# A vision tower on one core: in the scan stage, the three residual additions of an image move from slots 13, 14 and 15 to slot 14 (one) and slot 15 (two)

**Profile.** The page is one execution under the profiler, slowest core; times in us unless marked ns, Lnnn a source line. Parts: engine busy times, 40 slices in busy tenths (PEclk is TensorE's granted clock), DMA queues, the critical chain, the costliest instruction groups (busy, mean ns, idle before and its releaser), DMA issues. The chain is left out here.

```text
span 2063.1 us, 28840 instructions
## 1 busy us (share of the span) xinstructions
PE 1558.6 (76%) x7185; PEld 585.1 (28%) x7185; DVE 1438.1 (70%) x2196; ACT 1369.1 (66%) x1812; POOL 1015.7 (49%) x696
## 2 busy tenths in 40 slices
PE   6777437777777777776777777774889899889988
PEld 3333112222222222222222222222333333333433
DVE  3343128988898889888988898881466666666566
ACT  3667357776787778777877787771466656666566
POOL 2221138677877787777777877672122112221121
PEclk9999658899999899998999999896799999999999
DMA  4221169999999999999999999992445545445445
GB/s 152 78 78 58 43 152 216 242 241 243 241 245 237 242 240 247 237 247 237 246 236 249 235 246 234 249 239 76 144 150 170 174 164 174 151 164 178 156 149 172
DMA packets 131390, 393.67 MB, mean 191 GB/s; under 512 B 18657, under 2 KB 47873, under 8 KB 131073
## 3 DMA queue, kind: packets, MB, share of 16 engines
q10 hardware_dynamic: 37440, 209.28, 43.6%
q1 hardware_dynamic: 93888, 183.81, 30.0%
HBM read 329.26 MB, written 43.23 MB: 181 GB/s over the span
## 5 line engine op out<-in xcount | busy, mean ns | idle before, releaser
L718 POOL TENSOR_TENSOR cps<-dap,bcs 128x785 f32<-128x785 f32 x256 | 474.7, 1860 | 238.7 <-ACT dap L897 238.7
L1067 DVE TENSOR_TENSOR_SCAN ps<-dap,ps 128x786 f32<-128x786 f32 x256 | 458.9, 1793 | 55.1 <-ACT dap L894 55.0
L814 PE MATMUL ps<-chs,wsb 128*64 128x512 f32 (+1 forms) x1024 | 450.1, 568 | 60.8 <-ACT yall L962 59.3
L820 PE MATMUL ps<-cps,wdel 128*64 128x512 f32 (+1 forms) x1040 | 457.5, 569 | 2.7 <-ACT yall L962 2.7
L894 ACT ACTIVATE dap<-dts,aneg 128x786 f32<-128x786 f32 x257 | 242.8, 945 | 101.7 <-DVE dele L1077 89.7
L751 PE MATMUL ps<-stack,selbc 96*128 96x512 bf16 (+1 forms) x516 | 141.2, 357 | 223.0 <-DVE chs L1082 214.6
L1200 POOL TENSOR_TENSOR xn<-cene,rse 128x294 f32<-128x294 f32 x68 | 50.5, 763 | 509.2 <-ACT rse L1342 509.2
L897 ACT ACTIVATE dap<-dts,aneg 128x786 f32<-128x786 f32 x257 | 241.5, 940 | 58.8 <-POOL cps L718 58.8
L1353 ACT ACTIVATE hid<-ps,wsb 128x588 f32<-128x588 f32 x257 | 188.6, 746 | 136.8 <-PE ps L1266 136.3
L1047 DVE TENSOR_TENSOR ps<-ps,bcs 128x786 f32<-128x786 f32 x257 | 247.6, 963 | 37.9 <-PE ps L751 36.7
L1082 DVE TENSOR_TENSOR chs<-ps,bcs 128x785 f32<-128x785 f32 x256 | 247.7, 968 | 0.0
(11 more groups left out here) (172 smaller groups left out, 2446.2 us busy)
## 6 DMA issues: line engine op xcount, KB each, us to landing
dts<-dts_d ACTq DMA_DIRECT2D x260, 786.0 KB, 10.6
cb<-comb_d SPq DMA_DIRECT2D x264, 294.0 KB, 5.2
stack<-parts SPq DMA_DIRECT2D x204, 98.2 KB, 10.5
dts_d<-dtsb SPq DMA_DIRECT2D x17, 786.0 KB, 10.9
hx<-h_d SPq DMA_DIRECT2D x72, 147.0 KB, 4.9
h_d<-osb SPq DMA_DIRECT2D x102, 98.0 KB, 14.5
xin<-x_dram SPq DMA_DIRECT2D x16, 588.0 KB, 5.5
out_dram<-oute SPq DMA_DIRECT2D x64, 147.0 KB, 3.0
```

Of the source, the lines that this page charges most:

```text
L718: tt(cp[t % 8][:, :], dap[k][:, 1, 0:TC], bcs[par][:, d, 1, 0:TC], ALU.mult)\
L814: return nc.tensor.matmul(ps[0:64, BY + a, 0:size], lhs, ch[t % 2][:, at:at + size], start=(t % NJ == 0), stop=(t % NJ == NJ - 1))
L820: return nc.tensor.matmul(ps[64:128, BY + a, 0:size], wdel[t // QJ % 2][:, 64 * j:64 * j + 64], cp[t % 8][:, at:at + size], start=(j == 0) ...
L1067: nc.vector.tensor_tensor_scan(x, dap[k][:, 0, :], x, 0.0, ALU.mult, ALU.add)\
```

**Starting point.**

| what | value |
|---|---|
| time, median of 3 | 2070.78 us (2068.21 to 2081.85) |
| the profiled execution's own time | 2064.89 us, span 2063.1 us |
| DVE busy over the span | 1438.1 us (70%), 2196 instructions |
| TensorE (PE) matmuls | 1558.6 us (76%) |
| ScalarE (ACT) | 1369.1 us (66%) |
| GpSimd (POOL) | 1015.7 us (49%) |
| mean granted TensorE clock | 0.896 of full speed |

**Computes.**

```python
h = _L0_tok_ref(x, ...)                      # patches -> tokens, three copies side by side (L = 3 x 784)
h = h + _L0_attn_ref(_layernorm(h), ...)     # the scan stage; "h +" is the residual of this case
h = h + _L0_ffn_ref(_layernorm(h), ...)      # eight experts, two per token
# inside _L0_attn_ref, once forwards and once on the flipped sequence:
dA = jnp.exp(dt[..., None] * A)
dBx = dt[..., None] * Bm[:, :, None, :] * xc[..., None]
def step(h, inp):
    a, bx, c = inp
    h = a * h + bx
    y = jnp.einsum('bdn,bn->bd', h, c)
    return (h, y)
...
y = ys.transpose(1, 0, 2) + Dp * xc
y = y * jax.nn.silu(z)
return jnp.einsum('bld,ed->ble', y, out_w)
```

**Modification.** DVE's additions of the residual move one slot later for the first third and the second third; the third one stays in slot 15, behind the second. TensorE's projections stay where they are.

```diff
                         dve.wait_ge(T["y_mm"], tile(n, t - 2))
                         nc.vector.tensor_tensor(ch[k][:, :], x[:, 0:TC], bcs[par][:, d, 1, 0:TC], ALU.mult)\
                             .then_inc(T["ch"], 1)
-                        if t >= 13:
-                            add_residual(n, t - 13)
+                        if t >= TILES - 2:
+                            add_residual(n, t - (TILES - 2))
+                        if t == TILES - 1:
+                            add_residual(n, 2)
             for c in range(3):
                 add_residual(B, c)
```

**Forecast.** DVE was taken to pace the slots of the scan stage. 16 x 1.26 = 20 us at best, lowered to 17 us for the DMA and ScalarE's chores: 2070.8 - 17 is 2054 us, range 2042 to 2068 us.

**After the run.** Faster: a run takes 0.52% less time than it did.

| | before | after |
|---|---|---|
| time, median | 2073.36 us (20 runs, 2067.12 to 2089.16) | 2063.82 us (20 runs, 2052.65 to 2072.62) |
| ratio after / before | | 0.9948, 95% interval 0.9930 to 0.9966 |
| profiled execution, span | 2063.1 us | 2051.8 us |

The changed kernel is 0.5% faster, some 10 us. That is clear of noise and about half of what the moved wait seemed to offer. The two profiled executions took 2064.9 and 2053.6 us, 8 and 10 us under their kernels' medians; their difference, 11.3 us, is close to that of the medians.

A forecast was written before the change was run, and what follows sets the result against it.

The forecast's parts named there:

- The stop and its heir: DVE's 4.1 us stop per image in slot 13 shrinks to about 2.3 us, ahead of the product at L1047.
- The gain in the three slots: Slots 13 to 15: product starts 1.74 us earlier, less the addition's 0.48 us, leaving 1.26 us an image.
- The pair in slot 15: Second and third additions, back to back in slot 15, find projections ended or miss the last by 0.1 to 0.2 us.
- What comes off the gain: In the scan stage, the DMA's small lead and ScalarE's chores in the next image lower 20 us to 17 us.
- the best case: Sixteen images at 1.26 us each give 20 us in the scan stage at best.
- The other side: Late bank release delays third projection and next image's start: 1 us an image more, 2087 us; over 1% slower: 0.05.

**Why the prediction held, and where one step fell short.**

The prediction was 2054 us, 17 us less than before, in a range of 2042 to 2068 us; measured were 2063.8 us, some 10 us less, a ratio of 0.9948.

In what follows an image is one of sixteen, worked through in 16 slots numbered from 0; in each slot DVE scans one tile and then multiplies the input of the next, which TensorE has spread for it, and ScalarE makes two decay rows from what the DMA loads. Behind slots 12, 13 and 14 TensorE also does the three thirds of the output projection, whose results DVE adds to the residual.

**The main cause.** Moved from slot 13 to the end of slot 14, the first third's addition no longer keeps DVE from the scan of that slot, which runs while TensorE works on the projection: slots 13 to 15 of an image went from 16.10 to 14.74 us, 22 us in 16 images. About half of that was given back in other slots, 0.6 us an image. With only the second third's addition moved, the kernel took 2071.2 us against 2073.2, no difference (ratio 1.0001, 0.9967 to 1.0035). What was given back hangs on the full DMA: with the loads of decay rows cut to half, the same change moved the time from 2063.3 to 2012.5 us, 51 us.

**The stop and its heir: right.** The forecast was that DVE's stop of 4.1 us would shrink to one of about 2.3 us ahead of the next product, since its spread input stands behind the same projection. The trace has 2.25 us an image.

**The gain in the three slots: right.** 1.26 us an image was forecast, as 1.74 us less the 0.48 us of the moved addition; 1.36 us came.

**The pair in slot 15: right.** It was to find its projections ended or miss by 0.1 to 0.2 us; slot 15 took 4.46 us, which is the 3.51 us of a plain slot and two additions of 0.48 us.

**What comes off the gain: the term that was mis-sized.** The forecast took 3 us off 20 us for the DMA and ScalarE's chores, because loads landed in 10.6 us and the lead was about 14 us (its 235 to 249 GB/s are 234 to 249 in the page's slices). About 10 us came off. A landing time inside the lead says nothing of how busy the DMA engines are, and the trace of the kernel before has that number: the 16 engines were busy for a share of 1.02 at 242 GB/s (packets that start in a stretch are counted whole, so the share can pass 1). An image moved 242 GB/s x 68.2 us = 16.5 MB, so every microsecond saved asks for a higher rate than the engines were giving. They gave 244 GB/s after. ScalarE's wait for late decay rows went from 10.9 to 93.6 us in the stage (from 360 to 1370 us), above all in slots 14 and 15 and slot 0 of the next image; that the old stop of 4 us used to let the loads catch up there is how I read it. In its place ScalarE's wait for DVE ahead of the same rows fell from 78.6 to 13.1 us, so its waits grew by 17 us and not by 83, and DVE's waits for decay rows outside slot 13 didn't grow (55 and 54 us in the stage). What grew, by 10 us, is DVE's wait for the inputs that TensorE spreads, in slots 2, 7 and 10. The full DMA takes the gain back by way of TensorE, as the part on the clock below tells.

The Trainium skill, in "DMA: Bandwidth & Descriptors", section "Where 436 GB/s comes from", puts the limit for transfers between HBM and SBUF at about 358 GB/s. This trace doesn't agree for this mix of packets (131,073 of 131,390 are under 8 KB, and some go within SBUF): over the stage the engines are at share 1.02 with 242 to 244 GB/s, and at 0.86 with 205 GB/s when the loads were cut to three quarters, so the measurement decides. Nor is 244 a fixed ceiling here: over 2.6 us with the same share the rate was 306 GB/s, in the last line shown in this part.

**What the forecast didn't see: TensorE's clock.** In the old order with half loads TensorE stopped on average 1.17 us in slot 14, 0.59 us in slot 15 and 2.16 us in slot 1, and then did the sums and the next image's convolution in slots 1 and 2 mostly at a granted clock of 0.50 (the 1.2 GHz level); the convolution's matmuls took 725 ns in the mean, and slot 2, in which DVE waits for what stands behind them, took 5.27 us. In the new order it stopped for nothing in slots 14 and 15, and 2.6 us in slot 1; the clock stayed at 1.00 (2.4 GHz) there, the matmuls took 492 ns, and slot 2 took 3.61 us. With half loads the start of the next image thus gave 1.66 us, more than the 1.29 us of slots 13 to 15. The Trainium skill, in "TensorE: Matmul & The Clock Gate", section "Part 1: The HAM clock gate", says that the slow clock is the default and that activity releases it. The two traces agree in direction: the order in which TensorE stopped for less kept 1.00.

With whole loads this second gain came through in four images (65.0 to 66.1 us in place of 68). In five others the clock was 1.00 in slots 1 and 2 but 0.55 to 0.57 in slots 4 to 6, where it is 0.85 before, and slots 7 and 10 took 6.5 to 6.7 and 4.6 to 4.7 us in place of about 5.5 and 3.7 to 4.4. In the remaining five (past the first image) ScalarE was late with its first decay rows, by 3.35 us of waiting for the DMA in the one below; its copies out of PSUM came late behind that, TensorE stood 1.57 us for them in slot 1 and fell to 0.55 for the convolution. Over the stage the mean clock didn't rise: it was 0.89 before and 0.88 after from 360 to 1300 us, against 0.89 and 0.92 with half loads. Here is that image of the changed kernel with whole loads (L894 is a decay row, L814 a sum, L764 the convolution, L751 the spread input, L1047 DVE's product behind it):

```profile
435.92 0.95 ACT L894 ACTIVATE dap<-dts,aneg 128x786 f32<-128x786 f32 x1 [3.35 <-DMA dts<-dts_d]
...
440.29 0.64 PE L814 MATMUL ps<-chs,wsb 128*64 128x512 f32 x1 [1.57 <-ACT yall L962]
...
442.36 1.06 PE L764 MATMUL ps<-hf,wconv 128*64 128x512 f32 x1
...
445.33 0.98 DVE L1047 TENSOR_TENSOR ps<-ps,bcs 128x786 f32<-128x786 f32 x1 [1.97 <-PE ps L751]
```

and its stretch with the convolution (busy us of PE, PEld, DVE, ACT and POOL, granted clock, DMA share, GB/s):

```profile
442.00:444.60 2.60, 2.60 (x12) 0.87 (x8) 1.36 (x1) 1.65 (x2) 2.07 (x2) 0.55 1.03 306
```

A control for what the clock does to slot 2 stands in the old order with half loads: the one image whose clock was 1.00 in slots 1 and 2 has a slot 2 of 3.88 us, and the images beside it 5.3 us. That same image lost its clock in slots 4 to 6 and took 68.63 us, where the others took 67.7 to 68.8, without any wait for the DMA. So the low clock alone can take the gain back; the DMA's part is shown only over whole kernels, by the loads cut to a half and to three quarters, with which every image of the changed kernel past the first took 65 us. Why the clock falls in slots 1 and 2 in one order and not in the other isn't shown: the stops of 1.17 and 0.59 us are the difference that the traces have. With only the second third's addition moved, the stop in slot 15 went to nothing and that in slot 14 stayed at 1.15 us, and slot 2 still took 5.66 us.

**What was luck.** The forecast had no term for the clock and called 20 us the best case. Without the full DMA the same change is worth 51 us, far outside the range. Two effects that the forecast didn't have, a clock gain of up to 1.66 us an image and a DMA that lets little of it through, cancelled in large part, and that the time fell within the range owes something to that.

**The other side: not seen.** The strongest way to a slower kernel was that the late addition would push the third projection and the next image's first inputs. The third projection waited for nothing in slot 15.

**What stays open.** Whether the DMA is short on the average alone (254 GB/s would be wanted for 16.5 MB in 64.9 us, and 244 were given) or also in the short run of fast slots from 9 to 15 wasn't told apart. That none of the four short images follows another speaks for the average: each of the images behind them began with a wait of 2.2 to 2.3 us for the DMA and took 68.0 to 70.8 us. More buffers for the decay rows weren't tried. What sets off each fall of the clock wasn't tried either.

**What to carry to other kernels.**

Before costing a removed wait, read the DMA share of that stage: here it was 1.02 while ScalarE waited only 10.9 us for loads in 1010 us, and a landing time that fitted the lead didn't rule the DMA out as the next limit. When a wait changes its name, from DVE to the DMA as here, look at what the pacing engine waits for before calling it the loss: here that was TensorE, at its low clock. A wait that moves out of one engine's order ends at the next thing behind the same instruction (here 2.25 of 4.1 us), so walk one step further before counting. And cutting the suspected load in both kernels, the one before and the one after, shows what the change is worth without it: here 51 us in place of 10.

**What was not expected of the hardware.**

With half loads, the order with shorter stops of TensorE at the end of an image had a granted clock of 1.00 in place of 0.50 over the next image's convolution, and slot 2 took 1.66 us less. But a full clock there can be paid for later: where it fell to 0.55 to 0.57 in slots 4 to 6 instead, the image took 67.9 to 68.6 us all the same. And the DMA was a limit at share 1.02 with 242 to 244 GB/s, with 94 us of waits for it in the changed kernel, and none at share 0.86 with 205 GB/s.
